# Projecting all of V ahead of the scales, with a float32 copy of U kept in SBUF

**Trace summary.** How to read it: one execution, slowest core, us unless ns; L and a number is a source line. 1 busy time by engine, 2 the same in 40 slices (tenths; PEclk the granted TensorE clock), 3 DMA queues, 4 the chain that set the end, 5 groups by cost and what they waited for, 6 DMA issues and landing times.

```text
span 1003.1 us, 20075 instructions
## 1 busy us (share of the span) xinstructions
PE 974.8 (97%) x7083; PEld 730.4 (73%) x7083; DVE 872.4 (87%) x1667; ACT 621.9 (62%) x1112; POOL 405.6 (40%) x798
## 2 busy tenths in 40 slices
PE   5869999999999999999999999999999999999998
PEld 3337777777777777777777777777777777777777
DVE  4999988988889989889888898898988889988874
ACT  4455666666666666666666666666666666666675
POOL 1143434435434434344354254442443543534233
PEclk9999999999999999999999999999999999999999
DMA  8577889788888898988888988898888988888833
GB/s 264 148 187 205 213 213 212 203 212 209 211 196 227 210 203 220 217 194 213 208 216 216 202 213 206 210 218 207 208 203 216 218 193 218 212 208 217 201 65 69
DMA packets 219605, 202.72 MB, mean 202 GB/s; under 512 B 157936, under 2 KB 182640, under 8 KB 219504
## 3 DMA queue, kind: packets, MB, share of 16 engines
q1 hardware_dynamic: 219504, 201.43, 81.9%
HBM read 160.50 MB, written 3.15 MB: 163 GB/s over the span
## 4 chain that ended last, share of the span: by engine, by line
PE 93%; DVE 4%; issue 1%; SPq 1%; DMA 1%; ACT 0%; DVEq 0%; ACTq 0%
PE ps_pt L422 18%; PE ps_out L445 12%; PE ps_out L447 12%; PE ps_out L446 12%; PE ps_scores L406 12%; PE ps_scores L408 12%; PE ps_scores L407 12%; DVE probs L671 2%; DVE adj_in L660 1%; DMA v_stage<-v 1%; PE ps_out L392 1%; SPq L246 1%; PE ps_out L460 1%; DVE v_lo L653 1%; PE ps_out L378 0%
## 5 line engine op out<-in xcount | busy, mean ns | idle before, releaser
L521 ACT CAST pt_hi<-ps_pt 128x512 f16<-128x512 f32 x432 | 252.0, 584 | 330.6 <-PE ps_pt L422 329.3
L691 DVE TENSOR_TENSOR pt_lo<-ps_pt,pt_hi 128x512 f16<-128x512 f32 x432 | 295.4, 685 | 104.1 <-ACT pt_hi L521 100.2
L671 DVE CUSTOM_DVE_ANT_0 probs<-ps_scores,adj_in,s_unscale 128x1024 f32<-128x1024 f32 x288 | 367.4, 1276 | 2.7 <-PE ps_scores L408 0.6
L529 ACT ACTIVATE probs<-probs,exp_bias 128x1024 f32<-128x1024 f32 x288 | 331.6, 1151 | 20.6 <-DVE exp_bias L685 20.6
L350 POOL CAST planes<-probs 128x256 f16<-128x256 f32 x288 | 107.1, 400 | 489.3 <-issue 474.8
L422 PEld LDWEIGHTS ps_pt<-ident,probs 128*128 128x128 f32 x1728 | 215.0, 141 | 82.9 <-DVE pt_lo L691 3.4
L422 PE MATMUL ps_pt<-ident,probs 128*128 128x128 f32 x1728 | 259.4, 273 | 2.2 <-DVE pt_lo L691 2.2
L447 PE MATMUL ps_out<-pt_lo,v_hi 128*128 128x256 f16 x864 | 235.5, 273 | 0.0
L446 PE MATMUL ps_out<-pt_hi,v_lo 128*128 128x256 f16 x864 | 235.5, 273 | 0.0
L445 PE MATMUL ps_out<-pt_hi,v_hi 128*128 128x256 f16 x864 | 235.5, 273 | 0.0
L406 PE MATMUL ps_scores<-ut_hi,h_hi 128*128 128x512 f16 x576 | 218.7, 380 | 15.5 <-DVE unit_max L671 10.6
(11 more groups left out here) (67 smaller groups left out, 620.6 us busy)
## 6 DMA issues: line engine op xcount, KB each, us to landing
adj_in<-adj SPq DMA_DIRECT2D x288, 512.0 KB, 4.4
x_ln<-x SPq DMA_DIRECT2D x24, 128.0 KB, 4.6
v_stage<-v SPq DMA_DIRECT2D x6, 512.0 KB, 7.2
x_res<-x SPq DMA_DIRECT2D x24, 128.0 KB, 3.1
y<-out_sb SPq DMA_DIRECT2D x24, 128.0 KB, 3.1
planes_t<-planes SPq DMA_TRANSPOSE x144, 4.9
w_sb<-w SPq DMA_DIRECT2D x1, 64.0 KB, 1.9
```

What stands on the lines that cost most here:

```text
L521: nc.scalar.copy(pt_hi[:, t % PT_RING], ps_pt[:, t % 2]).then_inc(pt_hi_done, 1)
L529: nc.scalar.activation(piece, piece, ACT.Exp, bias=exp_bias[:, b:b + 1], scale=1.0, accum_out=unit_sum[:, b, u:u + 1]).then_inc(exp_done[b ...
L671: nc.vector.tensor_tensor_reduce(out=probs[:, slot[j, b, u], :], in0=ps_scores[:, n % 2, :], in1=adj_in[:, n % ADJ_RING, :].bitcast(F32), ...
L691: nc.vector.tensor_tensor(pt_lo[:, t % PT_RING], ps_pt[:, t % 2], pt_hi[:, t % PT_RING], ALU.subtract).then_inc(pt_lo_done, 1)
```

**Starting point.**

| what | value |
|---|---|
| time, median of 3 runs | 1004.62 us (1004.36 to 1004.64) |
| profiled execution, its time | 1004.92 us |
| profiled execution, its span | 1003.1 us |
| PE busy | 974.8 us (97%) |
| DVE busy | 872.4 us (87%) |
| ACT busy | 621.9 us (62%) |
| POOL busy | 405.6 us (40%) |
| chain that ended last | PE 93%, DVE 4% of the span |

**Task.**

```python
h = jnp.maximum(_layernorm(x, axis=-1), 0.0)
anchor_adj = jnp.einsum('md,de,ne->mn', h, weight, input)
scores = jnp.where(adj > 0, anchor_adj, NEG_PAD)
atten = jax.nn.softmax(scores / 0.07, axis=1)
return x + atten @ input
```

**Modification.** All twelve projections are made in the opening, ahead of the sum of the magnitudes, and alternate with the transposes on TensorE. ScalarE copies each projection in float32 over the columns of `vt` that it came from. In the first twelve steps ScalarE and VectorE split `ut_hi` and `ut_lo` from this copy in SBUF and no longer from `ps_out`; a bank of `ps_out` is free again once its copy is done.

```diff
             def transpose_h(j):
...
                 if j == 1:
-                    pe.wait_ge(ut_lo_done, HALF)
+                    pe.wait_ge(ut_copied, HALF)
...
             def project_v(h):
...
                 if h >= 2:
-                    pe.wait_ge(ut_lo_done, h - 1)
+                    pe.wait_ge(ut_copied, h - 1)
...
             transpose_h(0)
+            transpose_v(0)
+            transpose_v(1)
             for h in range(HALF):
-                transpose_v(h)
-            project_v(0)
-            project_v(1)
+                project_v(h)
+                if h + 2 < HALF:
+                    transpose_v(h + 2)
             add_magnitudes()
             for G in range(END):
                 j, g = divmod(G, STEPS)
                 if j < PAIRS:
                     scores(j, g)
-                if j == 0 and g + 2 < HALF:
-                    project_v(g + 2)
...
+            def copy_ut(h):
+
+                act.wait_ge(ut_ready, h + 1)
+                nc.scalar.copy(vt[:, h * BANK:(h + 1) * BANK], ps_ut(h)).then_inc(ut_copied, 1)
+
             def split_ut(h):
                 cols = slice(h * BANK, (h + 1) * BANK)
-                act.wait_ge(ut_ready, h + 1)
+                act.wait_ge(ut_copied, h + 1)
                 if h == 0:
                     act.wait_ge(scale_step, SCALE_STEPS)
-                nc.scalar.activation(ut_hi[:, cols], ps_ut(h), ACT.Copy, scale=scale[:, 1:2]
+                nc.scalar.activation(ut_hi[:, cols], vt[:, cols], ACT.Copy, scale=scale[:, 1:2]
                                      ).then_inc(ut_hi_done, 1)
...
             copy_wt()
             scale_h(0)
+            copy_vt(0)
+            copy_vt(1)
             for h in range(HALF):
-                copy_vt(h)
+                copy_ut(h)
+                if h + 2 < HALF:
+                    copy_vt(h + 2)
             split_ut(0)
             split_ut(1)
...
             def split_ut(h):
                 cols = slice(h * BANK, (h + 1) * BANK)
                 dve.wait_ge(ut_hi_done, h + 1)
-                nc.vector.scalar_tensor_tensor(out=ut_lo[:, cols], in0=ps_ut(h), scalar=scale[:, 1:2],
+                nc.vector.scalar_tensor_tensor(out=ut_lo[:, cols], in0=vt[:, cols], scalar=scale[:, 1:2],
                                                in1=ut_hi[:, cols], op0=ALU.mult, op1=ALU.subtract
                                                ).then_inc(ut_lo_done, 1)
```

More of the change, by code:

```diff
@@ L180, in gnn_attention @@
         ut_ready = sem("ut_ready")
+        ut_copied = sem("ut_copied")
         ut_hi_done = sem("ut_hi_done")
```

**Predicted.** Loads bound TensorE until V landed, then VectorE's masks and splits set the pace until TensorE took over at 76.19 us. The forecast was 1004.6 + 7.2 - 3.8 = 1008.0 us, range 1005.2 to 1010.6 us.

**After the run.** Run time went up by 0.56%.

The changed kernel took 1009.82 us (median of four executions, 1008.95 to 1010.59 us) against 1004.49 us (1002.89 to 1004.64 us): an estimated ratio of 1.0056, 95% interval 1.0039 to 1.0074, so it is slower, by about half a per cent. Its profiled execution took 1008.95 us with a span of 1007.2 us, 4.0 and 4.1 us more than the profiled execution before.

A forecast was written before the change was run, and what follows sets the result against it.

The forecast's parts named there:

- a shift ahead of 76 us: Opening and first steps: any shift of VectorE's work before 76 us should reach the kernel's end almost whole.
- The delay of the scales: Opening: projections ahead of the magnitude sum end at 25.7 us, not 18.5 us, so the scales come about 7.2 us later.
- The pace of 1.3 us per block: Opening: TensorE needs about 1.3 us per block, ScalarE's two copies 1.07 us, so TensorE paces twelve blocks, 15.6 us.
- the allowance of 3 us for the slow opening: Opening: 3 us added to 22.7 us at full pace, because the first 24 transposes took 0.22 us each, against 0.14 us.
- The return: VectorE, mainly between 20 and 30 us and in twelve splits: 3.8 us come back, 2.5 us idle plus 1.3 us.
- The splits were to fall to 0.62 us each out of SBUF: Twelve VectorE splits: from 0.71-0.75 us out of PSUM to about 0.62 us out of SBUF, 1.3 us in all.
- The end of the round trip: VectorE between 20 and 30 us: of 3.6 us idle, about 2.5 us was split, project, split, and goes.
- The sum: Whole kernel: 1004.6 us plus 7.2 us delay minus 3.8 us return gives 1008.0 us, slower by 0.34%.
- The forecast way to end not slower: Opening: TensorE at full pace, projections end at 22.7 us, 4.2 us lost against 3.8 us won, time 1005.0 us.

**Why the prediction was right on the direction and the range, and wrong in its terms.**

**The main cause.** The changed kernel is slower (1009.82 against 1004.49 us) because ten more float32 projections of 0.86 us each stand on TensorE ahead of the sum of the magnitudes, on which the scales and every split of U wait. V's arrival hides only part of them. With these projections alone added to the kernel before, with no copy and no split changed, the time rose to 1011.27 us, and the takeover, the point from which TensorE's own work sets the time to the end (76.19 us in the kernel before), came 6.27 us later. In the changed kernel, where the first split of U comes 6.15 us later, the shorter waits of the first twelve steps win back about 2 us.

**That a shift ahead of 76 us reaches the end almost whole** held: in the trace the takeover came 4.03 us later, and the span grew by 4.1 us.

**The delay of the scales** was put at 7.2 us and measured 6.15 us (the first split at 27.09 against 20.94 us). The pace of 1.3 us per block was right, and ScalarE's two copies of 0.59 us fitted under it. Mis-sized was the allowance of 3 us for the slow opening. It was not worked out: the row that it named, 24 transposes at 0.22 us each and not at 0.14 us, gives about 2 us. In the profiled execution the first eight transposes took 1.71 us and the first projection 1.55 us, where the later pace asks for 0.87 and 0.86 us, so the slow part cost 1.5 us; some 0.3 us went the other way, since the work began at 7.43 us and not at 7.1 us. The prediction had taken the pace of 24 transposes that were spread over the loads; in the changed kernel the full pace was there from 10.69 us on. This holds for one execution: in the kernel with unused projections put behind the magnitude sum, whose opening is the same up to that sum, the first projection took 1.96 us and the transposes behind it 0.85 us, so the slow part cost 2.35 us (0.84 + 1.10 + 0.41), and the projections ended at 25.51 us and not at 24.65 us.

**The return** was put at 3.8 us and measured 2.1 us. Two terms were off.

- The splits were to fall to 0.62 us each out of SBUF, 1.3 us in all. They did not get cheaper: twelve of them took 757 ns on the mean, against 747 ns out of PSUM. The prediction had halved a split of twice the columns (1.20 us), and so halved its fixed part too: 128 x 1024 took 1279 ns and 128 x 512 757 ns, from which 235 ns (2 x 757 - 1279) are an estimate of the part that does not shrink with the columns. The Trainium skill, in "VectorE: DVE Perf Modes", section "The perf-mode tier table", lists `tensor_tensor` in float32 at the same single rate from SBUF and from PSUM; the split is a `scalar_tensor_tensor` with one float32 and one float16 source, and its 757 and 747 ns agree.
- The end of the round trip, in which a split had to free a bank, TensorE to project into it and the next split to wait for that, was to give 2.5 us back. VectorE's waits for a split behind the first did go, all 2.86 us of them. But a wait for scores of 0.98 us came up ahead of the first masked add, which the prediction had put at nothing, and VectorE's waits in the first twelve steps fell by 1.9 us only, from 3.44 to 1.56 us. Part of the new wait is the clock: TensorE had idled for 3.2 us and ran the first scores at a granted clock of 0.50 (1.2 GHz). The Trainium skill, in "TensorE: Matmul & The Clock Gate", section "Part 1: The HAM clock gate", says that the reduced clock is the engine's default and that activity releases it; the 0.50 after the idle stretch agrees. With unused projections behind the magnitude sum and in the steps the clock stayed at 1.00, that wait fell to 0.57 us, and 52.72 us instead of 53.13 us passed between the first split and the takeover. The kernel before loses its clock in the same place (0.61 and 0.54 from 22 to 26 us, behind 3.18 us of idling), so the fall itself is not the change's doing.

The group of the twelve splits in the first 60 us of the kernel before (busy us, mean ns of one, idle before):

```profile
L646 DVE SCALAR_TENSOR_TENSOR ut_lo<-ps_out,scale,ut_hi 128x512 f16<-128x512 f32 x12 | 8.9, 747 | 3.8 <-ACT ut_hi L552 3.8
```

The same group in the changed kernel:

```profile
L656 DVE SCALAR_TENSOR_TENSOR ut_lo<-vt,scale,ut_hi 128x512 f16<-128x512 f32 x12 | 9.0, 757 | 0.9 <-ACT ut_hi L558 0.9
```

**The sum** was 7.2 - 3.8 = 3.4 us and is 6.15 - 2.12 = 4.03 us in the trace. Delay and return were both put too high, by 1.1 and 1.7 us, and the errors mostly cancel. The forecast way to end not slower, a full pace from the first instruction on, did not come: the slow part of the opening was half as long as allowed for, but it was there.

**What stays open.** The medians differ by 5.3 us, the two profiled executions by 4.0 us, and the profiled execution of the changed kernel was its quickest. Its four executions had mean granted clocks of 0.991 to 0.997, and nineteen of the kernel before, timed beside the variants, had 0.995 to 0.999. With the magnitudes added up earlier, executions at 0.993 were about 1.2 us slower than those at 0.998, though one at 1.000 lay between them. So part of the missing 1.3 us may be clock in the first steps, but within the changed kernel the order does not fit throughout (0.997 went with 1010.0 us, 0.995 with 1008.95 us), and no trace shows one of its slower executions. Another part may lie in the opening: the slow part cost 1.5 us in the trace of the changed kernel and 2.35 us in that of the kernel with unused projections. In all six traces, of both kernels and of the four variants, the time from the takeover to the end is 926.9 to 927.0 us, so whatever sets those executions apart lies ahead of it.

**What it was not.** ScalarE's added copies are not the cause: with all of them kept and six of the twelve projections moved back into the steps, the time was 1006.33 us. And the load need not cost its full length: with the magnitudes added up after the seventh projection, so that the scales and the first splits run under the rest of the projections, it was 1006.29 us. Both are still slower than the kernel before, by 0.14% and 0.17%.

**What to carry to other kernels.**

Work moved out of a loop into an opening is free only as long as the opening waits for its loads; here ten projections, 8.6 us of work, cost 6.15 us of delay for 2.1 us of return. Before moving it, ask which small result stands behind it in the engine's order, here the magnitude sum, and whether that result needs the moved work at all. And take the price of an operation from a row of the same shape: half of a row twice as long leaves out half of the fixed cost.

**What the runs showed of the hardware that was not expected.**

A split of 128 x 512 in float32 costs VectorE the same from SBUF as from PSUM (757 and 747 ns), and a split of 1024 columns took 1279 ns. An idle stretch of 3.2 us on TensorE was followed by scores at a granted clock of 0.50, each starting 0.43 us after the one before instead of 0.22 us. The kernel before, with projections in its steps, shows the same fall after 3.18 us of idling (0.61 and 0.54 from 22 to 26 us). With that stretch filled by two unused projections, and ten more in the steps, the clock stayed at 1.00, and the first masked add came 3.25 us after the first split (31.19 - 27.94) and not 3.65 us (30.74 - 27.09): unused work on an engine that waits can shorten what comes behind it. And TensorE's first transposes and projections ran at about half their later pace for a time that differed between executions: the first projection took 1.55 us in the changed kernel's trace and 1.80 to 1.96 us in those of the four variants, against 0.86 us later on. The windows of the changed kernel's trace show a granted clock of 1.00 there (6 to 10 us), so the cause stays open.
